# Sixteen-head attention: arrival-ordered prologue, four slots, twelve heads of probabilities, and the masks of the transposed scores moved from GpSimd to TensorE

## The edit

- Prologue: the second sequence's input is fetched ahead of the rotary tables, which are stored once and broadcast instead of twice. On ScalarE and VectorE the first sequence's steps come before those that need the second input. The filler products between the projections and the first period go from 36 to 10 and 8.
- Four slots instead of three: no slot is used twice, so its spare rows are not zeroed again and no placement waits for an earlier sequence.
- Probabilities of 12 heads are kept instead of 8. The weighing of heads 4 to 7 moves from the end of one period to the first step of the next.
- The masks of all 64 transposed scores are made by a product of 128 rows by 256 columns (bf16) that opens each accumulation; GpSimd's zeroing is left out for all of them, and the weighing waits for the exponentials instead. Eight products of zeros are put in front of each sequence's first transposed score.
- The attention has six periods; the last sequence's result is normalized inside the second part. The order of a few small operations changes.

```diff
@@ -34,7 +34,9 @@
 HA, DA = 16, 8
 CHUNKS = HA // 4
 PAIRS = HA // 2
-SLOTS = 3
+SLOTS = 4
+PROB_HEADS = 12
+RAW_1 = 8 * 128 + 8 * 64
 FIRST_N, LAST_N = 128, 128
 SCALE_A = float(np.float32(1.0) / np.sqrt(np.float32(DA)))
 
...
+        m["stacks"] = sb("stacks", [128, CHUNKS * T + 2 * SLOTS * CHUNKS * T], F32R)
+        m["raw1"] = sb("raw1", [128, RAW_1])
+        m["probs"] = sb("probs", [128, PROB_HEADS * 384])
         m["v"] = [sb(f"v{i}", [128, TILES * HB * DB]) for i in range(2)]
         m["parts"] = [sb(f"parts{i}", [128, 4, T], F32R) for i in range(2)]
         m["idle"] = sb("idle", [128, T], BF16)
-        m["early"] = sb("early", [128, 23 * T])
+        m["early"] = sb("early", [128, 21 * T])
         attention = attention_programs(nc, ctx, t, m, quad, pair, banks, window)
         window_buffers(nc, ctx, m, window)
         mlp = mlp_buffers(nc, ctx, m, window)
...
@@ -242,7 +245,7 @@
     N_CONST = 4
     STEPS = 8
     LAG = 3
-    PERIODS = range(SEQS + 3)
+    PERIODS = range(SEQS + 2)
 
     def pair_at(p, k):
 
@@ -251,6 +254,12 @@
     def v_half(i, b):
 
         return v[i][:].rearrange("p t (e b j) w -> p (t e) b j w", e=2, b=2)[:, :, b]
+
+    def masked_by_pe(s):
+        return live(s)
+
+    def prob_head(s, h):
+        return probs[:, (HA * s + h) % PROB_HEADS, :]
 
     def rows(seq):
         return slice(seq * TILES, seq * TILES + TILES)
@@ -262,9 +271,9 @@
         sp.dma_start(xa[:, rows(0), :], x_tiles[0]).then_inc(x_in[0], 16)
         sp.dma_start(ident[:], t["ident"]).then_inc(ident_in, 16)
         sp.dma_start(w_qk[:], t["a_w_qk"]).then_inc(w_qk_in, 16)
+        sp.dma_start(xa[:, rows(1), :], x_tiles[1]).then_inc(x_in[1], 16)
         for name, dst in (("rope_s", rope_s[:]), ("rope_c", rope_c[:])):
             sp.dma_start(dst, t["a_" + name]).then_inc(rope_in[name], 16)
-        sp.dma_start(xa[:, rows(1), :], x_tiles[1]).then_inc(x_in[1], 16)
         sp.dma_start(identb[:], t["identb"]).then_inc(const_in, 16)
         for name, dst in (("mask_q", mask_q[:]), ("w_v", w_v[:]), ("w_out", w_out[:])):
             sp.dma_start(dst, t["a_" + name]).then_inc(const_in, 16)
...
@@ -295,8 +298,6 @@
             rows_h, chunks = slice(64 * half, 64 * half + 64), slice(2 * half, 2 * half + 2)
             if half == 0:
                 sp.wait_ge(hi_set, count(s, 1))
-            if live(s - SLOTS):
-                sp.wait_ge(p_mm, count(s - SLOTS, HA, 8 * half + 7))
             sp.dma_start(dst[0:128:4, chunks, :, :], src[rows_h, 1:3, :]).then_inc(slots_in[s % 2][half], 16)
 
         def place_low(s, half):
@@ -326,17 +327,18 @@
                 place_max(p - 1)
             if p == 0:
                 place(2)
+            if p == 1:
+                place(3)
+            if p == 2:
                 load_out(sp, t, window, 0)
                 load_out(sp, t, window, 1)
-            if live(p + 1) and p + 1 >= SLOTS:
-                zero_rows(p + 1)
-                place(p + 1)
 
         place_key_rows(0)
         place(0)
         place_key_rows(1)
         place(1)
         place_key_rows(2)
+        place_key_rows(3)
         load_projections(sp, t, window, 0)
         for name in ("scales", "rope", "head_sum", "mask_q"):
             sp.dma_start(window[name][:], t["b_" + name]).then_inc(window["sems"]["const_in"], 16)
...
@@ -361,8 +362,10 @@
 
         def mask(s, h):
 
+            if masked_by_pe(s):
+                return
             pool.wait_ge(p_exp, count(s, HA, h))
-            diag = probs[:, h % 8, :].rearrange("p (a n) -> p a n", n=128)[:, 0:3:2, :]
+            diag = prob_head(s, h).rearrange("p (a n) -> p a n", n=128)[:, 0:3:2, :]
             nc.gpsimd.affine_select(out=diag, in_=diag, pattern=[[0, 2], [1, 128]], compare_op=ALU.is_ge, fill=0.0,
                                     base=0, channel_multiplier=-1).then_inc(p_set, 1)
 
@@ -386,6 +389,11 @@
 
             pool.wait_ge(hi_set, count(s, 1))
             nc.gpsimd.tensor_tensor(kq_lo[s % 2], qk[:], kq_hi[s % 2].bitcast(F32), ALU.subtract).then_inc(lo_set, 1)
+
+        def norm_result(s):
+
+            pool.wait_ge(rstd2_set, count(s, 1))
+            norm_apply(s, z[:, rows(s), :], mean_var2, rstd2, z_centred, z_set)
 
         def normed(s):
 
@@ -400,6 +408,7 @@
         low_part(1)
         normed(2)
         clear_slots(2)
+        clear_slots(3)
 
         def period(p):
             for k in range(STEPS):
...
@@ -411,9 +420,8 @@
                     add_rotated(p + 2)
                 if k == 4 and live(p + 2):
                     low_part(p + 2)
-                if k == 1 and live(p - 3):
-                    pool.wait_ge(rstd2_set, count(p - 3, 1))
-                    norm_apply(p - 3, z[:, rows(p - 3), :], mean_var2, rstd2, z_centred, z_set)
+                if k == (5 if p == SEQS + 1 else 1) and live(p - 3):
+                    norm_result(p - 3)
                 if k == 6 and live(p + 3):
                     normed(p + 3)
                 if (p, k) == (0, 5):
...
@@ -495,8 +504,6 @@
                 pe.wait_ge(slots_in[s % 2][k // 4], 48 * (s // 2 + 1))
             if k == 0:
                 pe.wait_ge(key_rows_in[s % SLOTS], 32)
-                if s >= SLOTS:
-                    pe.wait_ge(rows_zeroed, 32 * (s - SLOTS + 1))
             if s > 0 or k > 1:
                 pe.wait_ge(max_set, 2 * count(s, PAIRS, k - 2))
             else:
@@ -516,18 +523,27 @@
 
         def score_t(s, h):
 
-            if h == 0:
-                pe.wait_ge(max_in, 32 * count(s, 1))
             if s > 0 or h > 1:
                 pe.wait_ge(p_exp, count(s, HA, h - 2))
+            if h == 0:
+                zeros(pair[:, 0, 0:T], 8)
+                pe.wait_ge(max_in, 32 * count(s, 1))
             q, k = head_qk(s, h // 4, h % 4)
-            nc.tensor.matmul(pair[:, h % 2, 384 - LAST_N:384], k[:, 128:256], q[:, T - LAST_N:T], start=True, stop=True,
+            fresh = not masked_by_pe(s)
+            if not fresh:
+                diag = pair[:, h % 2, :].rearrange("p (a n) -> p a n", n=128)[:, 0:3:2, :]
+                nc.tensor.matmul(diag, mask_q[:, 0, :], identb[:].unsqueeze(1).broadcast_to([128, 2, 128]), start=True, stop=False,
+                                 skip_group_check=True)
+            nc.tensor.matmul(pair[:, h % 2, 384 - LAST_N:384], k[:, 128:256], q[:, T - LAST_N:T], start=fresh, stop=True,
                              skip_group_check=True)
-            nc.tensor.matmul(pair[:, h % 2, 0:256], k[:, 0:128], q[:, 0:256], start=True, stop=True,
+            nc.tensor.matmul(pair[:, h % 2, 0:256], k[:, 0:128], q[:, 0:256], start=fresh, stop=True,
                              skip_group_check=True).then_inc(p_mm, 1)
 
         def weigh(s, c):
-            pe.wait_ge(p_set, count(s, HA, 4 * c + 3))
+            if masked_by_pe(s):
+                pe.wait_ge(p_exp, count(s, HA, 4 * c + 3))
+            else:
+                pe.wait_ge(p_set, count(s, HA, 4 * c + 3))
             if c == 0:
                 pe.wait_ge(v_set, 2 * count(s, 1))
             if c == 0 and live(s - 1):
@@ -535,7 +551,7 @@
             for kt in range(2):
                 for j in range(4):
                     h = 4 * c + j
-                    src = probs[:, h % 8, 0:256] if kt == 0 else probs[:, h % 8, 256:384]
+                    src = prob_head(s, h)[:, 0:256] if kt == 0 else prob_head(s, h)[:, 256:384]
                     at = c // 2 * T
                     last = nc.tensor.matmul(bank_o[32 * j:32 * j + 32, at + kt * 128:at + T], v[s % 2][:, kt, h, :], src,
                                             start=(c == 0 and kt == 0), stop=(c % 2 == 1 and kt == 1), skip_group_check=True)
@@ -573,11 +589,11 @@
                 if live(s):
                     score_t(s, 2 * i)
                     score_t(s, 2 * i + 1)
+                if live(p):
+                    score(p, k)
                 if k == 0 and live(p - 1):
                     transpose_max(p - 1)
-                if live(p):
-                    score(p, k)
-                if live(p - 2) and k in (1, 3):
+                if live(p - 2) and k in (0, 1, 3):
                     weigh(p - 2, (k + 3) // 2)
                 if live(p + 2):
                     if k == 1:
@@ -590,18 +606,19 @@
                     project_v(p)
                 if k == 6 and live(p - 2):
                     project_out(p - 2)
-                if k in (6, 7) and live(p - 1):
-                    weigh(p - 1, k - 6)
+                if k == 7 and live(p - 1):
+                    weigh(p - 1, 0)
                 fill(p, k)
 
         transpose_x(0)
         pe.wait_ge(w_qk_in, 16)
         project_swapped(0)
         project_qk(0)
+        keep_busy(10)
         transpose_x(1)
         project_swapped(1)
         project_qk(1)
-        keep_busy(36)
+        keep_busy(8)
         pe.wait_ge(const_in, 16 * N_CONST)
         for p in PERIODS:
             period(p)
...
@@ -626,6 +643,11 @@
             for i in range(TILES):
```

(99 more changed lines are left out.)

## What the kernel has to compute

```python
B, T, D = 32, 256, 128
def attn(x):                                  # HA = 16 heads of width 8
    q, k, v = split(heads(x @ W_qkv.T))
    q, k = rope(q), rope(k)
    scores = q @ k.T / sqrt(8)
    scores = where(causal, scores, -inf)
    return merge(softmax(scores) @ v) @ W_out.T
def ffn(x):
    for l in range(2):                        # 8 heads of width 64, window 64, then a GELU-gated MLP
        x = layer(x, ...)
    return x
x = x + attn(layernorm(x))
x = x + ffn(layernorm(x))
```

## Baseline

| | before |
|---|---|
| time, median of 3 runs (lowest to highest) | 355.72 us (353.65 to 356.74) |
| the profiled execution's own time | 356.56 us |
| its span, slowest core (fastest core) | 354.8 us (337.5 us) |
| PE busy | 312.6 us, 88% |
| DVE / ACT / POOL busy | 207.6 / 192.6 / 141.4 us |
| granted TensorE clock, mean, slowest core (fastest core) | 0.855 (0.929) |
| masks on POOL (L366) | 64, 25.1 us busy |
| mask products on PE (L507) | 64, 16.0 us busy |
| exponentials on ACT (L805) | 64, 27.9 us busy |

### One profiled run, no edit

The page is one execution under the profiler, slowest core; times in us unless marked ns, Lnnn a source line. Parts: engine busy times, 40 slices in busy tenths (PEclk is TensorE's granted clock), DMA queues, the critical chain, the costliest instruction groups (busy, mean ns, idle before and its releaser), DMA issues.

```text
span 354.8 us, 7933 instructions; the slowest of 8 cores (337.5 to 354.8 us)
## 1 busy us (share of the span) xinstructions
PE 312.6 (88%) x3066; PEld 230.2 (65%) x3066; DVE 207.6 (59%) x420; ACT 192.6 (54%) x451; POOL 141.4 (40%) x205
## 2 busy tenths in 40 slices
PE   6698799999979996759899998999999999988844
PEld 4575465566556764447778777878778778776733
DVE  4367554433724436445595797868967957676413
ACT  2213242242444565245579786786795867866542
POOL 4165451221422668650155656344552543440000
PEclk9699755557955579867999999999999999999978
DMA  6168400210000022061002002020020020110001
GB/s 142 51 136 231 134 0 2 54 43 2 4 2 4 0 60 92 0 153 41 2 2 61 0 10 58 0 51 12 3 62 0 2 61 2 40 38 1 17 0 30
DMA packets 13829, 14.20 MB, mean 40 GB/s; under 512 B 2272, under 2 KB 11744, under 8 KB 13792
## 3 DMA queue, kind: packets, MB, share of 16 engines
q1 hardware_dynamic: 13792, 13.70, 15.4%
HBM read 5.56 MB, written 0.52 MB: 17 GB/s over the span
## 4 chain that ended last, share of the span: by engine, by line
PE 41%; issue 24%; POOL 17%; DVE 6%; ACT 4%; DMA 4%; SPq 2%; POOLq 0%; ACTq 0%
POOL b_heads L959 7%; PE bank L540 5%; POOL b_heads L973 4%; PE quad L436 3%; PE pair L524 3%; PE pair L526 2%; PE quad L507 2%; PE quad L510 2%; PE quad L1141 2%; PE quad L1151 2%; DMA xa<-L_attn_x_dram 2%; PE bank L1246 2%; DVE b_row_max L1348 2%; PE quad L513 2%; PE bank L566 2%
## 5 line engine op out<-in xcount | busy, mean ns | idle before, releaser
L959 POOL TENSOR_TENSOR b_heads<-b_rot_c,b_rot_s 128x256 f32<-128x256 f32 x64 | 46.7, 752 | 48.4 <-DVE b_rot_s L1377 48.2
L638 DVE TENSOR_REDUCE b_heads<-quad 128x2 f32<-128x256 f32 x64 | 32.4, 552 | 45.4 <-PE quad L513 45.3
L805 ACT ACTIVATE probs<-pair 128x384 f32<-128x384 f32 x64 | 27.9, 488 | 42.0 <-PE pair L526 41.3
L1526 ACT ACTIVATE b_p<-quad,b_neg_max 128x128 f32<-128x128 f32 (+1 forms) x128 | 39.0, 411 | 16.3 <-DVE b_neg_max L1353 16.1
L366 POOL TENSOR_SCALAR_AFFINE_SELECT probs<-probs 128x256 f32<-128x256 f32 x64 | 25.1, 408 | 53.2 <-ACT probs L805 53.0
L973 POOL TENSOR_TENSOR b_heads<-b_heads,b_rep 128x512 f32<-128x512 f32 x16 | 26.2, 1648 | 21.9 <-DMA b_rep<-b_rn 21.9
L1151 PE MATMUL quad<-ident,b_p 128*128 128x128 f32 x192 | 29.8, 288 | 4.4 <-ACT b_p L1526 3.8
L1348 DVE TENSOR_REDUCE b_row_max<-quad 128x4 f32<-128x512 f32 (+1 forms) x32 | 24.8, 818 | 9.7 <-PE quad L1141 9.7
L1151 PEld LDWEIGHTS quad<-ident,b_p 128*128 128x128 f32 x192 | 22.5, 145 | 12.3 <-ACT b_p L1526 10.3
L1362 DVE COPY probs<-quad 128x320 f32<-128x320 f32 x48 | 22.0, 486 | 9.5 <-PE quad L1151 9.1
L1389 DVE TENSOR_TENSOR b_heads<-b_heads,b_rep 128x512 f32<-128x512 f32 x16 | 13.6, 852 | 18.7 <-DMA b_rep<-b_rn 18.7
(11 more groups left out here) (233 smaller groups left out, 780.9 us busy)
## 6 DMA issues: line engine op xcount, KB each, us to landing
b_rep<-b_rn SPq DMA_DIRECT2D x32, 128.0 KB, 2.8
stacks<-parts SPq DMA_DIRECT2D x24, 128.0 KB, 2.5
early<-c_w_dram SPq DMA_DIRECT2D x2, 342.0 KB, 3.7
xa<-L_attn_x_dram SPq DMA_DIRECT2D x4, 128.0 KB, 5.4
b_sq_all<-b_w_qk_dram SPq DMA_DIRECT2D x1, 512.0 KB, 4.2
b_rope<-b_rope_dram SPq DMA_DIRECT2D x1, 512.0 KB, 5.0
b_w_o_all<-b_w_o_dram SPq DMA_DIRECT2D x2, 256.0 KB, 4.0
b_raw_w_qk<-b_w_qk_dram SPq DMA_DIRECT2D x1, 512.0 KB, 3.8
```

The costliest lines, as they stand in the source:

```text
L638: nc.vector.tensor_reduce(row_maxs[s % 2][:, i, c + 4 * j:c + 4 * j + 5:4], quad[:, j:j + 2, cols], AX.X, ALU.max).then_inc(max_set, 1)
L805: nc.scalar.activation(probs[:, h % 8, :], pair[:, h % 2, 0:384], ACT.Exp, scale=SCALE_A).then_inc(p_exp, 1)
L959: nc.gpsimd.tensor_tensor(w["heads"][s % 2][u][:, half, :], w["rot_c"][u % 2][:, half, :], w["rot_s"][u % 2][:, 1 - half, :], ALU.add).the ...
L1526: nc.scalar.activation(w["p"][:, h % 4, at:at + n], quad[:, h % 4, cols], ACT.Exp, bias=w["neg_max"][:, i, h:h + 1]).then_inc(s_["p"], 1)
```

## Timing with the edit

Change in run time: +6.7%.

The changed kernel takes 381.54 us (median of 4, 377.09 to 382.81), the kernel before 355.74 us. The ratio is 1.0675, with a 95% interval of 1.0485 to 1.0866; it rests on the executions in which neither die was slowed, so it is not quite the quotient of the two medians. The forecast of 342 us, with its range of 326 to 358 us, missed the size and the direction.

What follows compares the result with a forecast made beforehand. The prediction took TensorE to bound the attention, paced by the slowest core's granted clock. It summed 355.7 - 4 (prologue) + 9 (masks) - 8 (GpSimd, buffers) - 11 (clock) = 342 us, range 326 to 358 us.

Steps and rivals of the forecast that it cites:

- the price of a mask product: Attention on TensorE: 96 added products at 0.11 us each at full clock, twice that at half; 9 us added.
- The second step that failed: Attention on the slowest core: a third to a half of the half-clock stretches would run at full clock; 11 us saved.
- The prologue: Before attention: the first projection no longer waits behind the second input, and 18 fewer fillers run; 4 us saved.
- GpSimd's freed time and the deeper buffers: Attention: GpSimd loses 25.1 us of work, weighing stops queueing, free slots and the removed last period help; 8 us saved.
- The way to the other side: Slowest core stays at half clock, products cost 18 us, only the prologue gains: about 365 us; slower by over 1%, 0.16.
- the columns: Experiments' rival in the transposed scores: masks cost only their columns, 7 to 14 us; reordering changes nothing, 378 to 384 us.
- the new order of the stages or the removed fillers: Experiments' rival: the loss comes from the change's other parts; with masks on GpSimd still 375 us or more.
- the coarser waits or the denser run of 128-row products: Rival on the version with both masks first: these made it fast; a small 128-row product between heads leaves 327 to 333 us.

## Review

### Why the prediction was wrong

**The main cause.** The changed kernel is slower because each transposed score now opens with a mask product that uses all 128 rows of TensorE's array, put between the 32-row products of two heads that used to run side by side. The array changes its form twice a head, and the overlap is gone: two heads take 1.27 us instead of 0.43 at full clock, 2.12 instead of 0.73 at half. With the very same products, both masks ahead of both heads' 32-row products, the kernel took 327.43 us instead of 381.54. With one 8-column product of 128 rows a pair put back between the heads it took 383.08 us again (361.31 to 391.47), with an 8-column product of 32 rows in its place 328.34 us (326.9 to 329.87). The Trainium skill says it in "TensorEngine Tiling (Array Packing)", Key Properties: changing the tiling mode, not just the tile, drains the TensorE, while different tiles can work in parallel. The traces fit both, with the 0.43 us for two heads side by side and the 0.95 us once a full-height product parts them. What the change of form takes by itself, and what it costs that the second head's products stand behind a product of all rows, no run separates.

**The step that failed: the price of a mask product.** The prediction took 96 added products at 0.11 us each at full clock, twice that at half, and from this 9 us in the sum; the loss of overlap stood in it at nothing. The 0.11 us came from a run of 36 equal fillers, 4.09 us in all, where each product follows one of its own form. In its real place a mask took (1.27 - 0.43) / 2 = 0.42 us at full clock and 0.70 us at half, four and three times the estimate, for 64 of them 27 to 44 us of TensorE's time. The masks moved alone onto the kernel before cost 37 us (395.55 against 358.43), and the rest of the change with the masks left on GpSimd took 349.05 us, 32.5 us less than with them; the clock is in both figures. Cores with a like clock show the price without it. With the masks cut to 32 rows of the array (0.45 us a pair, masks included) they took 316.3 and 319.6 us at 0.968, and 335.5 us at 0.862; with the masks of 128 rows 336.0 to 336.9 us at 0.969, and 371.4 to 375.3 us at 0.858. As an estimate from these cores, that is some 18 us where the clock was high and some 35 us or a little more where it was low, against the 9 us taken.

**The second step that failed: the clock.** The prediction expected the stretches at half clock to shrink and took 11 us for it. The argument was that products of 128 rows would hold the clock up. As placed, they did not: the slowest core had a mean clock of 0.843 against 0.855, which over its span is 379.9 x 0.157 x 2 = 119 us at 1.2 GHz, against 103 us before. The order decided it: with the masks in pairs the slowest core had 0.957, 28 us at 1.2 GHz by the same sum. So the clock multiplies the loss. Cores of the changed kernel that happened to keep a clock of 0.969 took 336.0 to 336.9 us, and with the masks in pairs cores at 0.968 took 322.2 to 324.4 us: as an estimate the order itself is worth some 13 us there, and the other 41 of the 54 us come with the clock that it keeps. What the traces show before the fall are five cores at 1.00 with 157 to 160 matmuls in the stretch from 40 to 60 us and TensorE busy for 19.95 us of it; with the masks in pairs there are 182 to 209 in the stretches from 40 to 100 us, at 19.86 to 19.96 us busy, and the clock is 1.00 in all of them but one (0.97). Products of all rows are not what it takes: with the masks of 32 rows four of five runs had 0.941 to 0.973 on every core. Why the one falls and the other does not is not shown beyond this.

**What held.** The prologue was put at 4 us and gave 3.6 in the mean of the cores (on the slowest cores the first score starts at 18.50 us instead of 22.08). GpSimd's freed time and the deeper buffers were put at 8 us, and cores with a like clock bear that out: one of the kernel before took 332.4 us at 0.948, three with the masks of 32 rows 319.2 to 321.8 us at 0.947. That is 11 to 13 us with the prologue in it, so 7 to 10 us for the rest. With the masks left on GpSimd two cores took 324.8 and 326.2 us at 0.948, 6 to 8 us less than before, so some 3 to 4 us of it come without the freed time of GpSimd. The way to the other side was named as a slowest core that stays at half clock, 18 us for the products in full, and 365 us. It looked in the right place, but it too counted columns only, and priced the masks at less than half. Its sum does not come out either: 355.7 - 4 + 18 is 370 us, and the prediction's own price for the 96 products at half clock is 22 us, not 18.

**The rivals.** Were it the columns, the reordered version would have stayed at 381 us, and the 32-row masks, with the same columns, too; they took 327.43 and 323.57 us. Were it the new order of the stages or the removed fillers, the change with the masks on GpSimd would have stayed slow; it took 349.05 us. Were it the coarser waits or the denser run of 128-row products that made the reordered version fast, one small product more would not have undone it; with 128 rows it did (383.08 us), with 32 rows it did not (328.34).

### What to carry to other kernels

Price a product in its place in the queue: what form (rows by columns) stands before and after it, and which products ran side by side there. Where a full-height product must open several accumulations of small-row products, issue all the openings first, then the small ones. When TensorE is the bound and its clock moves, read the same stretch at both levels: a loss of a few tenths of a microsecond a pair can also cost the clock, and that was some three quarters of the 54 us between the two orders here.

### What was not expected

- Reordering 64 products, with no work taken out, turned a loss of 7% into a gain of 8% over the kernel before.
- A product of 8 columns cost 0.5 us a pair when it had 128 rows, and 0.02 us when it had 32.
- Masks on TensorE, in pairs, beat masks on GpSimd (327.43 against 349.05 us), though they are more work for the engine that sets the end: on cores with a like clock the two are nearly equal (322.2 to 324.4 us at 0.968 in pairs, 323.5 to 327.4 at 0.963 on GpSimd), but the version on GpSimd had cores between 0.84 and 0.97, the version in pairs none under 0.947.
